# Units of two images by four squares, with the other pair's norms and MLP inside them

**Profile.** The page is one execution under the profiler, slowest core; times in us unless marked ns, Lnnn a source line. Parts: engine busy times, 40 slices in busy tenths (PEclk is TensorE's granted clock), DMA queues, the critical chain, the costliest instruction groups (busy, mean ns, idle before and its releaser), DMA issues.

```text
span 256.0 us, 8309 instructions; the slowest of 8 cores (252.4 to 256.0 us)
## 1 busy us (share of the span) xinstructions
PE 223.3 (87%) x3316; PEld 129.7 (51%) x3316; DVE 159.1 (62%) x317; ACT 172.4 (67%) x420; POOL 103.7 (41%) x141
## 2 busy tenths in 40 slices
PE   3978999999899778879999889967889999999881
PEld 2446566566553445356656454334466555655320
DVE  3148788788645276465867674355399878787312
ACT  2464689777789668547978767944435777877970
POOL 4423486868477140517998846310000001111120
PEclk9999999999999968979999999995999999999999
DMA  6528000000006000000003300011055501100000
GB/s 173 147 56 208 26 5 3 4 3 0 4 3 164 5 3 3 0 3 1 4 3 84 86 4 3 3 42 41 14 123 124 131 7 24 22 18 16 21 13 21
DMA packets 7622, 10.30 MB, mean 40 GB/s; under 512 B 1920, under 2 KB 4128, under 8 KB 7584
## 3 DMA queue, kind: packets, MB, share of 16 engines
q1 hardware_dynamic: 7136, 8.98, 14.6%
q10 hardware_dynamic: 448, 0.79, 1.0%
HBM read 2.80 MB, written 0.52 MB: 13 GB/s over the span
## 4 chain that ended last, share of the span: by engine, by line
PE 80%; DVE 6%; ACT 5%; issue 4%; DMA 1%; POOL 1%; DVEq 0%; ACTq 0%; POOLq 0%
PE ps L1202 13%; PE ps L601 7%; PE ps L576 7%; PE ps L586 6%; PE ps L1256 6%; PE ps L614 5%; PE ps L597 4%; PE ps L620 3%; PE ps L387 3%; PE ps L630 3%; PE ps L461 2%; PE ps L445 2%; PE ps L550 2%; DVE mneg L873 2%; PE ps L559 2%
## 5 line engine op out<-in xcount | busy, mean ns | idle before, releaser
L961 POOL TENSOR_TENSOR kbx<-k,cst 64x1024 fp32r<-64x1024 f32 x30 | 57.5, 1917 | 37.2 <-ACT k L735 34.9
L873 DVE TENSOR_REDUCE mneg<-ps 128x8 f32<-128x512 f32 x64 | 41.5, 686 | 19.3 <-PE ps L576 19.1
L1308 DVE TENSOR_REDUCE m<-ps 128x1 f32<-128x512 f32 x64 | 40.1, 676 | 9.8 <-PE ps L1202 9.7
L1202 PE MATMUL ps<-rop,lop 127*128 127x512 f32 (+1 forms) x128 | 41.5, 438 | 2.3 <-DVE rop L1209 1.4
L749 ACT ACTIVATE ex<-ps 128x512 f32<-128x512 f32 x64 | 33.5, 600 | 14.1 <-PE ps L601 14.1
L1383 ACT ACTIVATE ex<-ps 128x512 f32<-128x512 f32 x64 | 34.7, 603 | 5.6 <-PE ps L1202 5.4
L1397 POOL TENSOR_TENSOR tmp<-nd,rcp 128x128 f32<-128x128 f32 x7 | 3.2, 460 | 71.8 <-DVE rcp L1324 71.8
L1202 PEld LDWEIGHTS ps<-rop,lop 127*128 127x128 f32 (+1 forms) x128 | 22.3, 193 | 13.8 <-DVE m L1308 3.9
L576 PE MATMUL ps<-kbx,qm 128*128 128x512 f32 x64 | 26.5, 487 | 2.3 <-DVE mneg L873 1.4
L865 DVE SCALAR_TENSOR_TENSOR qx<-ps,folds,cst 128x512 f32<-128x512 f32 x32 | 22.4, 743 | 1.9 <-ACT k L735 1.9
L601 PE MATMUL ps<-bst,keyhot 128*128 128x512 f32 x64 | 20.5, 430 | 0.0
(11 more groups left out here) (133 smaller groups left out, 335.3 us busy)
## 6 DMA issues: line engine op xcount, KB each, us to landing
kbx<-byr SPq DMA_DIRECT2D x4, 256.0 KB, 3.6
kbx<-bmq SPq DMA_DIRECT2D x4, 256.0 KB, 4.3
kbx<-bmq SPq DMA_DIRECT2D x8, 128.0 KB, 3.0
lop<-hi SPq DMA_DIRECT2D x6, 128.0 KB, 2.3
rop<-hi SPq DMA_DIRECT2D x6, 128.0 KB, 2.4
xa<-x_dram ACTq DMA_DIRECT2D x2, 256.0 KB, 4.8
byk<-biases_dram SPq DMA_DIRECT2D x4, 128.0 KB, 6.0
xq<-xb SPq DMA_DIRECT2D x32, 16.0 KB, 1.8
```

The source lines that it names most:

```text
L873: nc.vector.tensor_reduce(mneg[:, b, NH * t:NH * t + NH], ps[:, 2 + at % 2, :].rearrange("p (h m) -> p h m", h=NH), AX_X, ALU.max, negate= ...
L961: nc.gpsimd.tensor_tensor(pairs(kbx, b, a)[r], k32[r, b].unsqueeze(2).broadcast_to([64, 2, NH, WTOK]), head8[r].unsqueeze(1).unsqueeze(3). ...
L1202: return nc.tensor.matmul(out, lhs[:, i, nb * P:(nb + 1) * P], rhs[:, i, h * HALF:(h + 1) * HALF], start=True, stop=True)
L1308: nc.vector.tensor_reduce(m16[:, i % 2, nb, half:half + 1], ps[:, m % 3, :], AX_X, ALU.max).then_inc(n_red, 1)
```

**Timings so far.**

| | before |
|---|---|
| time, median of 3 runs | 257.19 us (257.07 to 259.33) |
| span of the profiled execution, slowest core (6) | 256.0 us |
| spans of the 8 cores | 252.4 to 256.0 us |
| busy: PE | 223.3 us (87%) |
| busy: ACT | 172.4 us (67%) |
| busy: DVE | 159.1 us (62%) |
| busy: POOL | 103.7 us (41%) |
| chain that ended last, by engine | PE 80%, DVE 6%, ACT 5%, issue 4% |

**Task.**

```python
def layernorm(x, g, b, eps=1e-05):
    mu = x.mean(-1, keepdims=True)
    var = ((x - mu) ** 2).mean(-1, keepdims=True)
    return (x - mu) * jax.lax.rsqrt(var + eps) * g + b
def _block(x, H, W, shift, mask, ...):
    shortcut = x                                   # [32, 1024, 32]
    h = layernorm(x, n1g, n1b).reshape(B, H, W, Cc)
    if shift > 0:
        h = jnp.roll(h, (-shift, -shift), (1, 2))
    xw = ...                                       # 16 squares of 8x8 tokens per image
    q, k, v = (qkv[0] * SCALE, qkv[1], qkv[2])     # 8 heads of 4
    attn = jnp.einsum('bhnd,bhmd->bhnm', q, k) + bias[None]
    if mask is not None: attn = attn + mask
    attn = jax.nn.softmax(attn, axis=-1)
    o = jnp.einsum('bhnm,bhmd->bhnd', attn, v) ... @ pw + pb   # rolled back
    x = shortcut + o.reshape(B, L, Cc)
    h2 = layernorm(x, n2g, n2b)
    return x + (jax.nn.gelu(h2 @ f1w + f1b, approximate=False) @ f2w + f2b)
t = layernorm(t, pe_g, pe_b)
for i, shift in enumerate((0, 4)):
    t = _block(t, H, W, shift, mask if shift > 0 else None, ...)
# non-local block, per image, n = 1024 tokens, c = 32
g_x = jnp.einsum('bcn,oc->bno', xf, Wg) + bg
f = jnp.einsum('bnc,bcm->bnm', xf.transpose(0, 2, 1), xf)
y = jnp.einsum('bnm,bmo->bno', jax.nn.softmax(f, axis=-1), g_x)
return jnp.einsum('oi,bihw->bohw', Wz, y.transpose(...)) + bz + x
```

**Modification.** The 128 partitions now hold, for a pair of images, each image's two halves of 512 tokens (2 images x 2 halves x 32 channels), and the two 512-column halves of a tile are the two pairs. A unit is two images by four squares. Units 0 to 3 are pair 0, 4 to 7 pair 1, then 8 to 11 and 12 to 15 the same of block 2. One loop runs over all 16 units, without a break between the blocks. The norm, MLP and next norm of a pair run inside the units of the other pair; those of the last pair run inside the first steps of the non-local block, beside the first image's scores. The non-local block's first ten score tiles are issued inside the last unit. The tokens are split into high and low parts by GpSimd (VectorE before), each image's operands take 12 transfers of 64 KB (6 of 128 KB before; image 0's second half was copied by VectorE and ScalarE before) and all are issued by SyncE. Extra matmuls that TensorE ran between waits in the second halves of the blocks (`keep_clock`) are gone.

The diff, cut; in it the lines that go away are shown only for the two `rest` loops and for SyncE's order of issue (those of the unit loops are the functions shown above):

```diff
         def contract(pe, blk, h):
             pe.wait_ge(s_gelu[h], 2 * blk + 2)
+            first = SHIFT * SIDE if blk == 0 else 0
+            rest = OWN - PART if blk == 0 else PART
+            for turn in range(2):
                 for i in range(QUAD):
+                    q = slice(C * i, C * i + C)
+                    second(blk, h, i, turn, folded[q, 0:PART], first, PART, turn == 0, turn == 1)
+                    mm = second(blk, h, i, 1 - turn, folded[q, PART:PART + rest], first + PART, rest, turn == 0, turn == 1)
+                if turn == 0 or blk == 0:
+                    between_halves(pe, mm)
+            if blk == 0:
+                for i in range(QUAD):
+                    q, o = slice(C * i, C * i + C), (i + 2) % QUAD
+                    r = slice(C * o, C * o + C)
+                    second(0, h, o, 0, folded[q, OWN:HALF], 0, HALF - OWN, True, False)
+                    mm = nc.tensor.matmul(folded[q, OWN:HALF], ident[r, r], xa[r, h * HALF:h * HALF + HALF - OWN],
+                                          start=False, stop=False)
+                between_halves(pe, mm)
+                for i in range(QUAD):
+                    mm = second(0, h, (i + 2) % QUAD, 1, folded[C * i:C * i + C, OWN:HALF], 0, HALF - OWN, False, True)
             mm.then_inc(s_f2[h], 1)
...
+        def block_of(u):
+            return u // UNITS0
+        def pair_of(u):
+            return u % UNITS0 // PAIR
+        def lower_strip(u):
+            return (u // 2 % 2 == 1) != (u >= TOTAL - PAIR)
+        def top_row(u):
+            return SIDE // 2 * pair_of(u) + WS * lower_strip(u)
...
+        def turn(u):
+            return u % PAIR if u >= PAIR else None
+        nothing = lambda: None
...
+            for u in range(TOTAL - 1):
+                k = turn(u)
+                pair, blk = pair_of(u - 4), block_of(u - 4)
+                more = blk == 0
+                early = k == 3 and more
+                def second_norm():
+                    pe.wait_ge(a_mxx, u + 1)
+                    pe.wait_ge(a_res, u - 1)
+                    centred_pairs(pe, 2 + 2 * blk, pair, (xa, xb)[blk])
+                def next_unit():
+                    values(u + 1)
+                    queries_keys(u + 1, True)
+                if k == 1:
+                    exp_scores(u, first=second_norm, third=lambda: variances_pairs(pe, 2 + 2 * blk, pair))
+                    pe.wait_ge(s_ln[pair], 2 * blk + 3)
+                elif k == 2:
+                    exp_scores(u, third=lambda: contract(pe, blk, pair))
+                    pe.wait_ge(s_mres[pair], blk + 1)
+                elif early:
+                    pe.wait_ge(s_ln[pair], 4)
+                    exp_scores(u, middle=next_unit)
                 else:
+                    exp_scores(u)
+                max_scores(u + 1, 0)
+                max_scores(u + 1, 1)
+                if k == 0:
+                    denominators(u - 1)
+                    pe.wait_ge(a_qx, u + 2)
+                    project(u - 2)
+                    values(u + 1)
+                    queries_keys(u + 2, True)
+                elif early:
+                    denominators(u - 1)
+                    max_scores(u + 1, 2)
+                    sums(u)
+                    queries_keys(u + 2, False)
+                    max_scores(u + 1, 3)
                 else:
...
+                    values(u + 1)
+                    if u + 2 < TOTAL and k != 2:
+                        queries_keys(u + 2, True)
+                    if u == 1:
+                        pe.wait_ge(s_late, 16)
+                    if u > 0:
+                        denominators(u - 1)
+                if k == 2 and more:
+                    pe.wait_ge(a_exp, 4 * u + 4)
+                    centred(pe, 3, pair, xb)
+                if not early:
+                    max_scores(u + 1, 2)
+                    max_scores(u + 1, 3)
+                    if u == 0:
+                        pe.wait_ge(s_fold, FOLDED)
+                    sums(u)
+                if k == 0:
+                    project(u - 1)
+                elif k == 1:
+                    pe.wait_ge(a_red, 4 * u + 8)
+                    expand(pe, blk, pair)
+                elif u >= 2:
+                    if k == 2 and more:
+                        variances(pe, 3, pair)
+                    project(u - 2)
+            last(exp_scores, denominators, sums, project)
...
+            for u in range(TOTAL):
+                k = turn(u)
+                pair, blk = pair_of(u - 4), block_of(u - 4)
+                more = blk == 0
+                next_early = k == 3 and more
+                n = 2 + 2 * blk
+                if k == 1:
+                    squares_pairs(act, n, pair)
+                if next_early:
+                    queries(u + 1)
+                    keys(u + 1)
                 for i in range(IMGS):
+                    if i == 2 and k == 1:
+                        logs_pairs(act, n, pair)
+                    if i == 2 and next_early:
+                        max_queries(u + 1)
+                    exps(u, i)
+                if next_early:
+                    values(u + 1, True)
+                if k == 1:
+                    reciprocals(act, n, pair)
+                if u > 0:
+                    sums_logs(u - 1)
+                    if k == 0:
+                        invert_sums(u - 1)
+                if u + 2 < TOTAL and k != 2:
+                    queries(u + 2)
+                    keys(u + 2)
+                if u > 0 and k != 0:
+                    invert_sums(u - 1)
+                if u + 1 < TOTAL and not next_early:
+                    values(u + 1)
+                if u + 2 < TOTAL and k != 2:
+                    max_queries(u + 2)
+                if k == 1:
                     table(GELU)
+                if k == 2 and more:
+                    squares(act, 3, pair)
+                sums_copy(u)
+                if k == 1:
                     for f in range(2):
+                        gelu(act, blk, pair, f)
                     table(EXP_AND_LN)
+                if k == 2 and more:
+                    deviations(act, 3, pair)
+                if u == UNITS0 - 2:
+                    bias_high(act, 1)
+                    act.wait_ge(s_late, 16)
...
+            for u in range(TOTAL - 1):
+                k = turn(u)
+                pair, blk = pair_of(u - 4), block_of(u - 4)
+                if k == 1:
+                    residual(dve, u - 2)
+                elif k != 2 and u >= 3:
+                    residual(dve, u - 3)
+                if k == 3 and blk == 0:
+                    normalised(dve, 3, pair, xb, xa)
+                    first_keys(u + 1)
+                spread(u + 1)
+                if k == 2:
+                    mlp_residual(dve, blk, pair)
+                for at in range(4):
+                    if k == 0 and at == 1:
+                        residual(dve, u - 2)
+                    if k == 1 and at == 3:
+                        normalised(dve, 2 + 2 * blk, pair, (xa, xb)[blk], hn)
+                    maxima(u + 1, at)
+                max_spread(u + 1)
+                if u == 0:
...
+            for u in range(TOTAL):
+                k = turn(u)
+                if k == 3 and UNITS0 - 1 <= u < TOTAL - 1:
+                    stage(u + 1)
+                    stage(u + 2)
+                    normalise(u - 2)
+                    spread(u + 1)
+                    stage(u + 3)
+                    spread(u + 2)
+                elif k == 2:
+                    normalise(u - 2)
+                elif k == 1:
+                    if u + 2 < TOTAL:
+                        spread(u + 2)
                 else:
+                    if u >= 2:
+                        normalise(u - 2)
+                    if u + 3 < TOTAL:
+                        stage(u + 3)
+                    if k == 0:
+                        normalise(u - 1)
+                    if u + 2 < TOTAL:
+                        spread(u + 2)
+                after(pool, a_kb, done["spread"])
+                after(pool, a_hs, done["staged"])
+                after(pool, a_ots, done["out"])
+                between(u)
...
+        def split(pool, h):
+            pool.wait_ge(s_mres[h], 2)
+            at = slice(h * HALF, (h + 1) * HALF)
+            nc.gpsimd.tensor_copy(hi4[:, at], xb[:, at]).then_inc(n_hi, 1)
+            pool.wait_ge(n_hi, h + 1)
+            nc.gpsimd.tensor_tensor(lo4[:, at], xb[:, at], hi4[:, at].bitcast(F32), ALU.subtract).then_inc(n_lo, 1)
...
             def rest():
-                for step in range(STEPS):
+                for step in range(AHEAD, STEPS):
                     e = step - LEAD
-                    if AHEAD <= step < SCORES:
+                    if step == CENTRE_AT:
+                        pe.wait_ge(a_res, TOTAL)
+                        centred_last(pe)
+                    elif step == VARY_AT:
+                        variances_last(pe)
```

(129 more changed lines are left out.)

777 lines of the change are left out of this document (279 added, 498 removed).

**Predicted.** TensorE was taken to bound the attention units, with time lost where half the tokens must finish before others start. 257.2 - 5.6 (block 1) - 16.8 (end of block 2) + 6 (last stage) gave about 241 us, range 234 to 250.

**Outcome.** The kernel now needs 12.2% more time.

The changed kernel takes 290.21 us (median; 289.24 to 290.60) against 257.46 us (257.07 to 259.33): a ratio of 1.122, 95% interval 1.115 to 1.129. It is 32.8 us slower, where 16 us less had been forecast. Some executions of a kernel fall into a slower state: the times given are medians of all runs, and the ratios compare only the fast ones. The kernel before was timed again beside the experiments, at 258.6 and 258.5 us, and their ratios are to these times. The profiled execution took 290.29 us, its span on the slowest core (6) is 288.5 us.

A forecast was written before the change was run, and what follows sets the result against it.

The forecast's parts named there:

- The last stage gives back 6 us: Last stage: 4 us for ScalarE's GELU and table loads plus 2 us for image 2's late operands, set against the savings.
- second term: Last stage: operands of image 2 come late behind SyncE's shift rows, 2 us lost.
- first term: Last stage: ScalarE's GELU and table loads now delay exponentials, 4 us lost.
- From the last unit to the first exponentials' scores 15 us instead of 31.8: End of block 2: with ten score tiles in the last unit, it and six steps take 15 us, 16.8 us saved.
- Two pairs' MLP in block 1's units cost 10 us each: Block 1: norm unit 3.4 us extra, contraction unit as much, first windows some 3; 20 us for both pairs, 5.6 saved.
- The other side of the forecast: Nine units with another pair's work each wait 3 us more: 27 us on top, some 268 us; chance of slower 0.05.
- TensorE bounds the units: Attention units: TensorE sets the pace in the steady stretch, one unit starting every 6.94 us.

**Why the prediction was wrong.**

Forecast 241 us (234 to 250), 0.91 for faster; measured 290.2, a miss of 49 us. By stretches (profiled executions): attention up to the last unit's start was forecast 5.6 us shorter and came out 8.3 longer, 13.9 us off; from there to the first scores for the non-local exponentials 16.8 us shorter were forecast and 0.2 came out, 16.6 us off; the rest was forecast 6 us longer and came out 24.5 longer, 18.5 us off.

**The main cause of the slowdown is SyncE's queue.** A transfer within the chip costs the queue about 0.63 us (0.59 to 0.61 busy and 0.04 behind it), whether it carries 2, 16, 64 or 128 KB, and TensorE stands still until the operands, or the row of maxima behind them, have been issued. The change doubles the operand transfers of an image from 6 to 12, because an image now lies in two groups of 32 partitions, and puts 16 token copies and 4 stores ahead of a row of maxima that TensorE already wants. TensorE waited 23.4 us for these in three places (6.6 us for image 0's operands, 5.4 for image 2's, 11.4 for the row), and did not wait for them at all in the kernel before. With the same transfers in the order in which they are needed the kernel took 273.9 us in place of 290.2; with 6 transfers of 128 KB per image in place of 12 of 64 KB (the first half of each image's operands sent twice, the second left out), 279.5; with both, 267.4, so 22.8 of the lost 32.8 us.

Point by point:

- *The last stage gives back 6 us: 4 for ScalarE's GELU and table loads among the exponentials and 2 for operands of image 2 that come late behind SyncE's rows.* The failed step, by its second term. From the first exponentials' scores to the end the kernel lost 24.5 us: 16.8 us in two waits for the queue (5.4 for image 2's operands, 11.4 for the row), the rest mostly TensorE's own work at a mean clock of 0.88 instead of 1.00. The second term was named but priced at 2 us without counting transfers: 12 per image at 0.63 us are 7.6 us (7.9 to 8.8 measured) and 2.0 us of landing, and the wait behind image 3's operands, the token copies and the stores was not looked for at all. The profile before held the price, in the queue's issue times of operand transfers (ns), and the diff holds the count:

```profile
L1419 SPq DMA_DIRECT2D lop<-lo x4: 591/592/599, 169.7 to 198.1; - x4
```

  The first term came out near in size by luck: with the transfers in order of need and 6 per image this stretch was 3.9 us longer than before, but TensorE waited there no longer for exponentials than before (0.9 and 0.7 us in both kernels). The 3.9 us are TensorE's own time, busy 57.7 us instead of 54.0: the contraction of the MLP, 2.2 us, and tiles at a clock of 0.84 from 200 to 210 us.
- *From the last unit to the first exponentials' scores 15 us instead of 31.8, 16.8 us saved.* Nothing was saved (31.6 us). Image 0's 12 operands held TensorE 6.6 us and, with that wait and after it, its clock was 0.74, 0.75, 0.60 and 0.72 in the four windows from 170 to 210 us (1.00 is the upper level of 2.4 GHz, 0.50 the lower of 1.2). The change itself set up that wait: it puts score tiles that need image 0's operands ahead of the last unit's own remaining scores, so these stood behind (tile at 179.72 us, the unit's scores at 180.74); no run moved the tiles. But the queue is not all of it: with the transfers in order of need and 6 per image this stretch still took 28.0 us, 3.2 of them that wait. The 15 us covered the unit and six steps together, without the terms of their chain: VectorE's maxima, residuals and norm take 7.1 us of it, and four matmul groups (two of the last pair's norm, its expansion and the non-local values) 7.1 us at half clock, where with extra matmuls and the clock at 1.00 they took 3.9. The change also removes the extra matmuls that the kernel before ran between its score tiles, at a clock of 1.00 from 190 to 200 us; the forecast gave that no price, and no run put them back alone.
- *Two pairs' MLP in block 1's units cost 10 us each against 25.6 us of waiting, 5.6 us saved.* The direction failed too. The four units that carry pair 0's MLP take 44.4 us and pair 1's 41.9, against 27.8 for four steady ones: 16.6 and 14.1 us on top, 30.7 where 20 were forecast and the kernel before lost 25.6. From unit 5's start to unit 13's that is 86.3 us instead of 81.6; from there to unit 16, where the forecast left the time as it was, another 2.2 us are lost (28.3 against 26.1). The chain of waits of unit 7 (its start is at 75.27 us) shows where the time goes:

```profile
75.12 1.28 ACT L413
76.42 0.38 ACT nd L826
76.83 1.27 ACT ge L432 x2
78.14 0.74 PE ps L439 x8
...
78.94 0.74 PE ps L439 x8
...
79.72 0.45 PE ps L439 x8
80.17 0.29 PE ps L474 x8
80.50 0.47 PE ps L439 x8
80.99 0.57 DVE xb L503
81.56 0.24 DVE xb L505
81.80 0.17 DVE xb L503
81.98 0.15 DVE xb L505
...
82.17 0.74 PE ps L633 x2
```

  A table load, a copy and two GELUs on ScalarE, then the contraction in four groups, each waiting for the one before (2.8 us; in two groups it took 1.45 before), then four VectorE operations, and only then L633, the next unit's scores for the maxima, whose two PSUM banks the contraction's result occupied until then. Inside another unit these are as serial as between blocks. With the transfers in order of need and 6 per image this loss was untouched (114.8 us from unit 5's start to unit 16's, 114.6 without these edits, 107.7 in the kernel before). No run took the MLP out of the units, so its division over these waits is read from the chain and not tested.
- *The other side of the forecast: in-order queues couple badly, 27 us more, some 268 us, at 0.05.* The kind was right, the place was not: it was put into nine attention units, and 22.8 of the lost 32.8 us came from one queue in the last stage.
- *TensorE bounds the units.* Right for units without another pair's work: 6.9 us from start to start in both kernels.

The Trainium skill, page DMA: Bandwidth & Descriptors, section Issuing engines are not separate DMA queues, says that issuing on several engines only saves the time that a sequencer takes to initiate a transfer, which is usually small beside the transfer. Here it is not small: 12 issues fill the queue for 7.9 to 8.8 us and the last lands 2.0 us later, and halving the issues at equal bytes gained 10.7 us. The same page of the Trainium skill, section Rules for kernel authors, advises joining many small transfers into one large one, and the run agrees by that gain. On the clock, the Trainium skill, page TensorE: Matmul & The Clock Gate, section HAM oscillation — how this bites in real kernels, says that a wait for a transfer lets the clock fall, so that the next work starts slow; the trace agrees (0.74 and 0.75 during and after the 6.6 us wait).

**What to carry to other kernels.**

Count the transfers of each issuing queue in a stage and multiply by the queue's cost of one, read from the profile before, before moving a layout that splits transfers; then read the queue in its order and ask, for each transfer that an engine waits for, what stands ahead of it. A queue can be the limit with the DMA engines busy 12% of the time and the compute engines waiting. A serial chain put inside another pipeline's unit hides only if nothing of that unit needs its buffers, its banks or its place in an in-order engine: here four such units together took 14 to 17 us more than four steady ones.

**What was unexpected of the hardware.**

- The queue's cost of a transfer within the chip hardly depended on its size: a median of 0.61 us for 2 KB, 0.59 for 16 KB and for 64 KB, 0.60 for 128 KB, with single ones of 1.5 to 1.9 us. The stores to DRAM, 16 KB each, took it 0.42 us.
- ScalarE's queue takes as long for a transfer as SyncE's (two in 1.23 us), and the two ran side by side: 3 us less from the end of the split to the first score tile.
- 26 matmuls of 128 constant columns took 6.00 us at a clock of 1.00, 0.23 us each: 2.8 us more than the wait of 3.2 us that they filled, about what the half clock cost on the four matmul groups behind it. With the further ones, 13.0 us on the chain, the kernel took 7.1 us more.
